# Strassen's block products in the gate and up projections of the last 2048 FF columns

**Profile.** How to read it: one execution, slowest core, us unless ns; L and a number is a source line. 1 busy time by engine, 2 the same in 40 slices (tenths; PEclk the granted TensorE clock), 3 DMA queues, 4 the chain that set the end, 5 groups by cost and what they waited for, 6 DMA issues and landing times.

```text
span 1394.9 us, 17944 instructions; the slowest of 8 cores (1376.4 to 1394.9 us)
## 1 busy us (share of the span) xinstructions
PE 1355.9 (97%) x6468; PEld 627.0 (45%) x6468; DVE 564.4 (40%) x1026; ACT 388.9 (28%) x714; POOL 189.2 (14%) x103
## 2 busy tenths in 40 slices
PE   5999999999969999999999999999999999999998
PEld 5444444454424444444444444444444444444444
DVE  5756875357801211121112555642222222223566
ACT  4722332214753112112212444421111111111224
POOL 0034332227091000000010222200000000000000
PEclk9999999999989999999999999999999999999999
DMA  9673452479578611113011435560030100100113
GB/s 203 173 157 84 94 117 39 66 161 249 121 68 157 130 22 40 23 38 61 1 61 27 103 91 157 115 204 1 0 121 0 61 0 1 61 0 1 61 61 121
DMA packets 107030, 113.49 MB, mean 81 GB/s; under 512 B 92608, under 2 KB 92864, under 8 KB 104256
## 3 DMA queue, kind: packets, MB, share of 16 engines
q1 hardware_dynamic: 103920, 78.46, 21.9%
q0 software_dynamic: 2736, 33.56, 13.2%
q10 hardware_dynamic: 288, 0.33, 0.1%
HBM read 108.66 MB, written 8.39 MB: 84 GB/s over the span
## 4 chain that ended last, share of the span: by engine, by line
PE 92%; DMA 4%; DVE 2%; ACT 1%; issue 1%; DVEq 0%; SPq 0%; ACTq 0%; POOLq 0%
PE P L514 28%; PE P L547 24%; PE P L500 14%; PE P L387 6%; PE P L416 5%; PE P L529 4%; PE P L485 4%; PE P L401 3%; DMA S<-wff 3%; PE P L429 2%; PE P L376 1%; DVE HT L733 1%; DMA HT<-XHa 1%; DVE qs L749 1%; PE P L470 1%
## 5 line engine op out<-in xcount | busy, mean ns | idle before, releaser
L514 PE MATMUL P<-S,GB 128*128 128x512 bf16 x1776 | 391.4, 380 | 13.1 <-DMA S<-wff 13.1
L547 PE MATMUL P<-T,S 128*128 128x512 bf16 x1536 | 334.3, 379 | 0.0
L834 DVE TENSOR_TENSOR R<-R,P 128x1024 f32<-128x1024 f32 x110 | 134.4, 1221 | 400.6 <-PE P L514 400.5
L514 PEld LDWEIGHTS P<-S,GB 128*128 128x128 bf16 x1776 | 174.0, 98 | 224.4 <-issue 16.1
L547 PEld LDWEIGHTS P<-T,S 128*128 128x128 bf16 x1536 | 150.3, 98 | 181.2
L500 PE MATMUL P<-T,S 128*128 128x512 bf16 x1024 | 225.1, 379 | 0.3 <-ACT GB L1082 0.3
L1082 ACT ACTIVATE GB<-P,pv 128x512 bf16<-128x512 f32 x128 | 86.4, 688 | 257.0 <-PE P L500 257.0
L500 PEld LDWEIGHTS P<-T,S 128*128 128x128 bf16 x1024 | 100.2, 98 | 121.3 <-issue 0.8
L1114 ACT ACTIVATE sl<-P 128x512 bf16<-128x512 f32 x88 | 52.5, 597 | 361.2 <-PE P L547 361.2
L855 DVE SCALAR_TENSOR_TENSOR GB<-sl,P 128x512 bf16<-128x512 bf16 x88 | 60.6, 688 | 208.0 <-PE P L547 205.9
L387 PE MATMUL P<-S,HT 128*128 128x512 bf16 x448 | 103.1, 383 | 3.2 <-DVE HT L733 3.2
(11 more groups left out here) (114 smaller groups left out, 873.8 us busy)
## 6 DMA issues: line engine op xcount, KB each, us to landing
S<-wff POOLq DMA_DIRECT2D x8, 2048.0 KB, 18.2
xsA<-xkv SPq DMA_DIRECT2D x16, 512.0 KB, 6.4
xsB<-xkv SPq DMA_DIRECT2D x16, 512.0 KB, 4.1
R<-xkv SPq DMA_DIRECT2D x16, 512.0 KB, 10.2
xsD<-xkv SPq DMA_DIRECT2D x16, 512.0 KB, 3.9
y<-R SPq DMA_DIRECT2D x14, 512.0 KB, 2.6
S<-wgT SPq DMA_DIRECT2D x2, 2048.0 KB, 10.3
S<-wuT SPq DMA_DIRECT2D x2, 2048.0 KB, 9.9
```

Source lines behind the costliest of these rows:

```text
L514: mm = e.matmul(P[pr][:, hf * 512:(hf + 1) * 512], GB[n % 2][:, hc * 512 + tile * 128:hc * 512 + tile * 128 + 128], S[ws][:, hc * 1024 + h ...
L547: mm = e.matmul(bank(b), S[sw][:, c * 1024 + hc * 128:c * 1024 + hc * 128 + 128], T[:, c * 2048 + t * 512:c * 2048 + t * 512 + 512], start ...
L834: e.tensor_tensor(rrow(i), rrow(i), src, ALU.add).then_inc(*v_r((n, tile)))
```

**Starting point.**

| | before |
|---|---|
| median of 3 runs (lowest, highest) | 1387.01 us (1383.28, 1485.1) |
| profiled execution, its own time | 1396.44 us |
| span of its slowest core (all cores) | 1394.9 us (1376.4 to 1394.9) |
| PE busy | 1355.9 us, 97% |
| DVE busy | 564.4 us, 40% |
| ACT busy | 388.9 us, 28% |
| POOL busy | 189.2 us, 14% |
| chain that ended last | PE 92%, DMA 4%, DVE 2%, ACT 1% |
| from 950 to 1300 us | PE busy 350 of 350 us, DVE 10.1 to 17.2 us of each 50, POOL 0 |

**Task.**

```python
def _L0_ffn_ref(x, w_gate, w_up, w_down):      # x (4, 4096, 1024); HIDDEN = 3072; integer weights
    SCALE = 1.0 / 127.0
    ...
    wg = _dequant(w_gate, x.dtype)             # w * SCALE
    wu = _dequant(w_up, x.dtype)
    wd = _dequant(w_down, x.dtype)
    gate = jnp.einsum('bsd,hd->bsh', x, wg)
    up = jnp.einsum('bsd,hd->bsh', x, wu)
    h = jax.nn.silu(gate) * up
    return jnp.einsum('bsh,dh->bsd', h, wd)

x = _layernorm(x + _L0_attn_ref(x, ...), axis=-1)
x = _layernorm(x + _L0_ffn_ref(x, w_gate, w_up, w_down), axis=-1)
```

**Patch.** The first 1024 FF columns are computed as before. The other 2048 columns are cut into units of 512 columns by 1024 tokens (8 units, k), each unit into two halves of its column blocks (q) and gate and up (m): 32 products ("quads"). A quad is a 2x2 by 2x2 block product, computed with seven products of 4 matmuls in place of eight. GpSimd forms the three weight sums and two differences of a quad, VectorE the three token sums and two differences of each 1024 tokens. ScalarE copies products 5 and 2 from PSUM to qc; VectorE combines the products into float32 tiles ED and CC, in four steps (D, C, S, F); ScalarE takes silu of gate's, and GpSimd multiplies by up's. A quad is interleaved with two down tiles ("fillers") of 8 matmuls each in units 1 to 6, with one of 16 in unit 0, and with one of 8 in unit 7; each is added to R by VectorE, 64 half tiles in place of 32. The tail has the down tiles of unit 7.

```diff
+    TX = at("TX", 6144, BF16, oS2)
+    TY = at("TY", 4096, BF16, oS3 + 8 * KB)
+    qc = at("qc", 1024, F32, oS2 + 12 * KB)
+    ED = at("ED", 1024, F32, oS0)
+    CC = at("CC", 1024, F32, oS0 + 4 * KB)
+    WX = at("WX", 6144, BF16, oXA)
+    WG = [at("WG%d" % k, 4096, BF16, o) for k, o in enumerate((oS4, oS1))]
+    WU = [at("WU%d" % k, 4096, BF16, o + 8 * KB) for k, o in enumerate((oS4, oS1))]
+    WN = [at("WN%d" % k, 4096, BF16, o) for k, o in enumerate((oS0 + 8 * KB, oS3))]
...
+    bM1, bM3, bM4, bM5, bM2, bM7, bM6 = 2, 3, 4, 5, 6, 6, 7
...
+    def wsum(m, q, x):
+        o = ((q * 2 + m) * 3 + x - 1) * 512
+        return WX[:, o:o + 512].rearrange("p (c n) -> p c n", c=4)
...
+    TAIL = [4, 5, 0, 1, 2, 3, 6]
+    LASTB = (7, 4, 0, 1)
+    tpair = {4: 5, 5: 0, 0: 2, 1: 5, 2: 0, 3: 2, 6: 5}
+    def fillers(k, q, m):
+        n = 4 * q // 2 + m
+        if k == 0:
+            return [("b", 19, n)], []
+        if k == 7:
+            return [("u", 6, n)], []
+        return [("u", k - 1, 2 * n)], [("u", k - 1, 2 * n + 1)]
...
+        def prod(b, lhs, rhs, start=True, stop=True):
+            for c in range(4):
+                mm = e.matmul(bank(b), lhs[:, c, :], rhs[:, c, :],
+                              start=start and c == 0, stop=stop and c == 3)
+            return mm
+        def down(f):
+            if f[0] == "b":
+                second(f[1], f[2], 3, "wn0")
+                return
+            k, t = f[1], f[2]
+            take(0, 1)
+            pe.wait_ge(*d_un[k % 2].at(k))
+            hidden_ready(k)
+            for hc in range(4):
+                for hf in range(2):
+                    mm = e.matmul(bank(hf), gtile(k, hc, t),
+                                  WN[k % 2][:, hc * 1024 + hf * 512:hc * 1024 + hf * 512 + 512],
+                                  start=(hc == 0), stop=(hc == 3))
+            mm.then_inc(*p_s(f))
+            free[0] = free[1] = v_r.at(f)
+        def quad(k, q, m):
+            p, u = k // 4, (k, q, m)
+            A = lambda i, j: wblk(k, m, q, i, j)
+            behind3, behind6 = fillers(k, q, m)
+            pe.wait_ge(*g_w.at(u))
+            take(bM5)
+            prod(bM5, wsum(m, q, 3), tok(p, 1, 1))
+            take(bM2)
+            prod(bM2, wsum(m, q, 2), tok(p, 0, 0)).then_inc(*p_m(u + ("Q",)))
+            take(bM4)
+            pe.wait_ge(*v_t.at((p, 21)))
+            prod(bM4, A(1, 1), tok(p, 1, 0))
+            take(bM1)
+            pe.wait_ge(*v_t.at((p, 1)))
+            prod(bM1, wsum(m, q, 1), tsum(p, 1)).then_inc(*p_m(u + ("1",)))
+            take(bM3)
+            pe.wait_ge(*v_t.at((p, 12)))
+            prod(bM3, A(0, 0), tok(p, 0, 1)).then_inc(*p_m(u + ("3",)))
+            for f in behind3:
+                down(f)
+            take(bM6)
+            pe.wait_ge(*a_q.at(u))
+            pe.wait_ge(*v_t.at((p, 3)))
+            prod(bM7, A(0, 1), tsum(p, 3))
+            pe.wait_ge(*v_t.at((p, 2)))
+            prod(bM6, A(1, 0), tsum(p, 2)).then_inc(*p_m(u + ("6",)))
+            for f in behind6:
+                down(f)
+            free[bM5] = a_q.at(u)
+            free[bM4] = v_m.at(u + ("C",))
+            free[bM1] = free[bM3] = v_m.at(u + ("S",))
+            free[bM7] = free[bM6] = v_m.at(u + ("F",))
+        def hidden_ready(k):
+            pe.wait_ge(*g_m.at((k, 1, 1) if k < 7 else (7, 1, 0)))
+            if k == 7:
+                pe.wait_ge(*v_y.at(0))
+        def tail_half(k, t, b, first, last):
+            pe.wait_ge(*d_un[k % 2].at(k))
+            hidden_ready(k)
+            for hc in range(4):
+                for hf in range(2):
+                    mm = e.matmul(bank(b + hf), gtile(k, hc, t),
+                                  WN[k % 2][:, hc * 1024 + hf * 512:hc * 1024 + hf * 512 + 512],
+                                  start=first and hc == 0, stop=last and hc == 3)
+            return mm
...
+        for u in PRODS:
+            quad(*u)
+        for t in TAIL[:2]:
+            b = tpair[t]
+            take(b, b + 1)
+            tail_half(6, t, b, True, False)
+        for t in TAIL:
+            b = tpair[t]
+            if t == 6:
+                take(b, b + 1)
+                tail_half(6, t, b, True, False)
+            elif t < 4:
+                take(b, b + 1)
+            tail_half(7, t, b, t < 4, True).then_inc(*p_s(("u", 7, t)))
+            free[b] = free[b + 1] = v_r.at(("u", 7, t))
+        last_tile()
 
...
+        def quad(k, q, m):
+            u = (k, q, m)
+            behind3, behind6 = fillers(k, q, m)
+            ve.wait_ge(*p_m.at(u + ("1",)))
+            ve.wait_ge(*a_q.at(u))
+            if m:
+                ve.wait_ge(*a_m.at((k, q, 1)))
+            elif (k, q) != (0, 0):
+                ve.wait_ge(*g_m.at((k - 1 + q, 1 - q, 1)))
+            e.tensor_tensor(ED[:, 0:512], bank(bM4), qc[:, 0:512], ALU.subtract)
+            e.tensor_tensor(ED[:, 512:1024], bank(bM1), qc[:, 512:1024],
+                            ALU.subtract).then_inc(*v_m(u + ("D",)))
+            ve.wait_ge(*p_m.at(u + ("3",)))
+            if m:
+                ve.wait_ge(*a_m.at((k, q, 0)))
+            elif (k, q) != (0, 0):
+                ve.wait_ge(*g_m.at((k - 1 + q, 1 - q, 0)))
+            e.tensor_tensor(CC[:, :], bank(bM3, 2), qc[:, :], ALU.add).then_inc(*v_m(u + ("C",)))
+            ve.wait_ge(*v_m.at(u + ("D",)))
+            e.tensor_tensor(ED[:, :], ED[:, :], bank(bM1, 2), ALU.add).then_inc(*v_m(u + ("S",)))
+            for f in behind3:
+                down(f)
+            ve.wait_ge(*p_m.at(u + ("6",)))
+            ve.wait_ge(*v_m.at(u + ("S",)))
+            e.tensor_tensor(ED[:, :], ED[:, :], bank(bM7, 2), ALU.add).then_inc(*v_m(u + ("F",)))
+            if u == (7, 1, 1):
+                gv = gview(7)[:, :, 1, 0, :]
+                ve.wait_ge(*v_m.at(u + ("F",)))
+                e.tensor_tensor(gv, gv, two(ED[:, :]), ALU.mult).then_inc(*v_y(0))
+            for f in behind6:
+                down(f)
+        def token_sum(p, x):
+            B = lambda j, l: tok(p, j, l)
+            out, in0, in1, op = {
+                1: (tsum(p, 1), B(0, 0), B(1, 1), ALU.add),
+                2: (tsum(p, 2), B(0, 0), B(0, 1), ALU.add),
+                3: (tsum(p, 3), B(1, 0), B(1, 1), ALU.add),
+                12: (B(0, 1), B(0, 1), B(1, 1), ALU.subtract),
+                21: (B(1, 0), B(1, 0), B(0, 0), ALU.subtract)}[x]
+            e.tensor_tensor(out, in0, in1, op).then_inc(*v_t((p, x)))
+        def newton4(g):
+            o = 96 * g
+            cols = ln[:, o:o + 96].rearrange("p (t s) -> p t s", t=4)
+            mu, v, h, y, z, sh = [cols[:, :, k] for k in (MU, VAR, NM, RS, TMP, SH)]
+            step = [0]
+            def ready():
+                ve.wait_ge(*v_nb.at((g, step[0])))
+                step[0] += 1
+            ve.wait_ge(*v_ag.at(67 + 4 * g))
+            e.tensor_scalar(h, v, EPS, 0.5, ALU.add, ALU.mult).then_inc(*v_nb((g, 0)))
+            ready()
+            e.tensor_scalar(y.bitcast(I32), h.bitcast(I32), 1, None,
+                            ALU.logical_shift_right).then_inc(*v_nb((g, 1)))
+            ready()
+            e.tensor_scalar(y.bitcast(I32), y.bitcast(I32), -1.0, RSQ,
+                            ALU.mult, ALU.add).then_inc(*v_nb((g, 2)))
+            for r in range(3):
+                ready()
+                e.tensor_tensor(z, y, h, ALU.mult).then_inc(*v_nb((g, 3 + 3 * r)))
+                ready()
+                e.tensor_tensor(z, z, y, ALU.mult).then_inc(*v_nb((g, 4 + 3 * r)))
+                ready()
+                e.scalar_tensor_tensor(y, z, -1.5, y, ALU.add,
+                                       ALU.mult).then_inc(*v_nb((g, 5 + 3 * r)))
+            ready()
+            e.scalar_tensor_tensor(sh, mu, -1.0, y, ALU.mult, ALU.mult).then_inc(*v_nb((g, 12)))
...
+        for n in range(3):
+            for hc in range(8):
+                gate_up(n + 1, hc, frot[(2 * hc + 1) % 4])
+                if n == 1 and hc == 3:
+                    ve.wait_ge(*p_up.at((1, 7)))
+                    ve.wait_ge(*p_w.at(15))
+                    ve.wait_ge(*d_row[14].at("x3"))
+                    ve.wait_ge(*d_row[15].at("x3"))
+                    for x in (1, 2, 3, 12, 21):
+                        token_sum(0, x)
             for tile in range(4):
-                i = 4 * (n % 4) + tile
-                if n == 11 and tile == 3:
-                    last_tile()
-                    continue
                 second(16 + n, tile)
-                if n >= 8 and i < 14:
-                    ve.wait_ge(*v_r.at((16 + n, tile)))
-                    ln_stats(64 + i, rrow(i))
-                    if i >= 8:
-                        neg_mean(64 + i)
+        for k, q, m in PRODS:
+            quad(k, q, m)
+            n = 2 * q + m
+            if k == 2 and n:
+                ve.wait_ge(*p_up.at((3, 7)))
+                ve.wait_ge(*p_s.at((19, 3)))
+                token_sum(1, (1, 3, 21)[n - 1])
+            if k == 3 and n == 3:
```

(208 more changed lines are left out.)

51 lines of the change are left out of this document (25 added, 26 removed).

**Outcome.** The edit cost 3.0% of the run time.

| | before | changed |
|---|---|---|
| median | 1385.78 us | 1427.49 us |
| ratio, 95% interval | | 1.0299, 1.0267 to 1.0331 |
| span of the profiled execution, slowest core | 1394.9 us | 1422.5 us |
| from the first pair of gate and up blocks of the second 512 tokens to the end, core 1 | 959.60 to 1394.9: 435.3 us | 949.93 to 1422.5: 472.6 us |
| same part, range over the eight cores | 435.3 to 436.1 us | 471.1 to 473.3 us |

On core 1 the changed part of the program is 37.3 us longer, though it has 128 matmuls fewer. The other 4 us of the 41.7 between the medians aren't in this part.

The account below looks back on a forecast made before the run. TensorE was taken to bound the gated part, but to wait for VectorE: 1387 - 27.6 + 29 + 3 + 6 + 5 + 2 + 7, about 1411; with overlap 1409 us, range 1392 to 1424.

Parts of the forecast that it names:

- VectorE's hand-overs: In the gated part, TensorE would wait for VectorE's steps, whose order counts; in units 1 to 6 that takes the whole gain.
- 128 matmuls fewer: Gate and up of 2048 columns: seven products in place of eight leave 896 of 1024 matmuls, giving back 27.6 us.
- second filler waits for banks 0 and 1, units 1 to 6: In each of 24 quads, banks free after about 5.4 us, TensorE has 4.3 us of matmuls: about 1.2 us stall, 29 us.
- two Newton chains: The two grouped chains for the layer norm's reciprocal square roots delay a D by some 2.5 us each: 5 us.
- unit 0, product 2 waits for step F: In unit 0, product 2 waits for VectorE's step F, about 0.75 us x 4 = 3 us.
- unit 7, the same: In unit 7, product 2 waits for step F, about 1.4 us x 4 = 6 us.
- token sums: VectorE's sums of the tokens for the products: 2 us added.
- tail: At the end, VectorE needs over 3 us for each of six rows, TensorE hands one over each 1.7 us: about 7 us.
- overlap: Some of the summed waits overlap, so about 1411 us becomes 1409 us.
- off the path: GpSimd has about 16 us of work in two quads of 21 us, a quad ahead, so it delays nothing.

**Why the prediction was wrong.**

The forecast was 1409 us (1392 to 1424), slower than before; measured were 1427.5 us, 3.0% slower. The direction and the mechanism, VectorE's hand-overs eating the saved matmuls, held. One term was far too small. The part that was changed, from about 950 us on, grew by 37.3 us, which alone would have put the kernel at 1423 us, at the edge of the range; the rest came from ahead of this part or from the scatter of where it begins.

**Main cause.** Strassen's products save 128 matmuls, 27.6 us, but VectorE's additions and the Newton chains cost about 65 us in the same part: waits of TensorE, a lowered clock behind the longest of them, and a later end. With GpSimd held during the two Newton chains and the filler's addition put ahead of step S, and with the layout transfers ahead of this part made plain, the kernel takes 1384.8 us, 0.9987 (0.9961 to 1.0013) of before; with neither edit, in the same base, 1418.1 us, and the kernel before with the same plain transfers 1382.2 us. These two causes explain all but 2.6 of those 35.9 us. They don't explain why nothing is gained: with both edits the part is still 1.3 us longer than before, since the shorter Newton chains and their clock, units 0 and 7, the token sums and the tail still eat the 27.6 us.

By the trace of the changed kernel, core 1 (a wait is TensorE's gap with the 0.16 us that a matmul's listed duration covers of it):

| term | forecast, us | measured, us |
|---|---|---|
| 128 matmuls fewer | -27.6 | -27.6 |
| second filler waits for banks 0 and 1, units 1 to 6 | 29 | 21.7 (23 quads; the 24th wait is in the first Newton gap) |
| two Newton chains | 5 | 26.5 (gaps 10.7 and 11.0, lowered clock 2.5 and 2.3) |
| unit 0, product 2 waits for step F | 3 | 3.4 |
| unit 7, the same | 6 | 5.0 (two, and the same wait ahead of the tail; another is in the second Newton gap) |
| token sums | 2 | 1.5 |
| tail | 7 | 6.9 (gaps 2.6, and 11.2 us behind the last matmul, before 6.9) |
| sum | 24 | 37.4 (measured 37.3) |

The forecast then took 2 us off its sum for overlap.

**The step that failed: "The two grouped Newton chains delay a D by some 2.5 us each: 5 us".** They cost 26.5 us. The 2.5 us fit 13 small instructions at the price of those in the kernel before, 0.15 to 0.27 us each, where GpSimd stood idle, and the forecast passed GpSimd as "off the path" because its own work fitted in the time. But the change put the weight sums, ten instructions of 1.15 us in a row, right beside the chain, and nine of the 13 VectorE steps then ended 0.02 to 0.03 us behind a running GpSimd instruction: most took 0.93 to 1.01 us in place of 0.17. The chain took 10.6 us, and 3.5 us with GpSimd held, which alone took 12.6 us off. The other part that was missing is the clock: behind both gaps the granted clock was 0.50, 1.2 GHz, for 4 to 5 us of matmuls, which cost 2.5 and 2.3 us. With GpSimd held it still fell, so a chain of 3.5 us, near the forecast's size, also costs more than its own length.

The Trainium skill, page "SBUF — State Buffer", section "Who interferes with whom", states this: VectorE and GpSimd share a pair of ports, a VectorE instruction with two SBUF inputs or in a two-port mode contends with a GpSimd instruction that reads SBUF, and the one that comes second "fully blocks". The traces agree: TENSOR_TENSOR on four numbers took 1.00 us beside GpSimd and 0.17 us without it; the additions with one input in PSUM took 1.22 us in either case, and BATCH_NORM_STATS2 with one SBUF input 0.69. TENSOR_SCALAR on four numbers, with one SBUF input, took 1.00 us beside GpSimd and 0.17 us with it held; whether it ran in a two-port mode no trace shows.

**What was too high: the filler's wait, 1.2 us forecast, 0.92 measured.** The forecast let VectorE take 5.4 us from product 1 to the freed banks and let 20 matmuls cover 4.3, which is 1.1 and not the 1.2 that it went on with; over 24 quads that slip alone is some 2 us. Measured are 5.24 and 4.32 us. The sum took 1.22 us for each of VectorE's steps in a row, but they start 1.13 us apart, the next overlapping the end of the last; D begins 0.41 us behind product 1's last matmul in place of 0.31, which takes part of that back. The mechanism itself was right: the addition of the first filler moved ahead of one step took away 23 of the 24 waits and 18 us of the time, with the same instructions.

**GpSimd's own results were in time**, as forecast: no wait of TensorE in this part was ended by it. It did its harm through VectorE: in the Newton chains, and in the wait for the token sums (1.5 us), where one of VectorE's sums took 2.18 us beside it in place of about 1.2.

**The tail was sized right.** VectorE takes over 3 us a row while the tiles come faster. Its timeline in the changed kernel, one addition of a row to the next:

```profile
1396.51 1.23 DVE L1005 SCALAR_TENSOR_TENSOR R<-PS,R 128x1024 f32<-128x1024 f32 x1
...
1399.72 1.23 DVE L1005 SCALAR_TENSOR_TENSOR R<-PS,R 128x1024 f32<-128x1024 f32 x1
...
1402.86 1.23 DVE L1005 SCALAR_TENSOR_TENSOR R<-PS,R 128x1024 f32<-128x1024 f32 x1
```

That is 3.1 to 3.2 us a row, against 1.7 us for its 8 matmuls. TensorE's last matmul ends at 1411.3, the kernel at 1422.5.

What is left open: about 4 us of the 41.7 aren't in the changed part. In single executions the cores begin it up to 19 us apart; what moves them wasn't tried.

**What to carry to other kernels.**

A change that saves matmuls in a stage that TensorE fills is worth only what the helpers' hand-overs leave: write down, for each PSUM bank, the chain from the matmul that fills it to the one that reuses it, and put the step that frees a bank ahead of steps that only make results. Here that order alone took 18 of 1418 us off. When work goes to an idle GpSimd, ask not only whether it is done in time, but which VectorE instructions between SBUF tiles run beside it: a serial chain of tiny ones can pay almost a whole GpSimd instruction at a step, as nine of 13 did here.

**What the runs showed of the hardware.**

- A VectorE step on four numbers per partition took 0.17 us alone and up to 1.01 us beside GpSimd; its price was the rest of the GpSimd instruction, not its own size. The other way round it holds too: in the changed kernel a GpSimd sum that takes 1.15 us took 2.20 us (at 1201.33) beside a 128x2048 bf16 sum of VectorE, and the VectorE sum behind it took 2.18 us in place of about 1.2.
- Idle gaps of TensorE of 10.6 and 10.9 us lowered its clock to 1.2 GHz on all eight cores. Shorter gaps did so on all or some, as the table shows (in one execution each). So a gap of two to four microseconds may cost 1.3 to 2.9 us on top of its own length, and the same program pays that on one core and not on the next.

| gap | cores of eight with a lowered clock behind it |
|---|---|
| 4.0 us, both edits | 8 |
| 3.9 us, GpSimd held alone | 7 |
| 3.5 us, GpSimd held alone | 8 |
| 2.55 us for the token sums | addition moved alone 0, both edits 4, without the Newton rounds 5 |
| 2.54 us, Newton chain, both edits | 5 |
| 2.10 us ahead of the tail | changed kernel 0, GpSimd held alone 1, addition moved alone 0, both edits 2, without the Newton rounds 6 |
| 1.54 us, without the Newton rounds | 0 |

- Consecutive VectorE steps of 1.22 us start 1.13 us apart, so a chain of them is shorter than the sum of its durations.
